# Output projection of batch 0 inside the attention, routing of batch 1 beside the second expert layer's first blocks

### What is the reference?

```
x = z + 0.5 * moe(layernorm(z))            # 8 experts, top 2, 128 -> 512 -> 128, exact gelu
x = x + attention(layernorm(x))            # 16 heads of 64, softmax(q k^T / 8) v, then @ fco_w + fco_b
x = x + 0.5 * moe(layernorm(x))

moe(x):  logits = x @ gate_w;  top_w, top_idx = top_k(logits, 2);  top_w = softmax(top_w)
         out = sum over the two experts of top_w * (gelu(x @ w1[e] + b1[e]) @ w2[e] + b2[e])
```

### What was edited?

The eight tiles of batch 0 are projected between heads 16 and 17 (numbered from 0), where `early_project` first waits for the work of head 16 to end. The layer norm, the transposes, the router, the slot numbers and the weights of batch 0 stand at the first steps of heads 24 to 31, which are now written out instead of looped; four of the 16 scatters of batch 0 stand in the last head. After the attention come the projection of batch 1, twelve scatters on GpSimd beside it, and the blocks of batch 0, in which the last transposes, the logits, the router and the slots of batch 1 stand as asides after blocks 1 to 9. `early_xh` and `early_xl` are new tiles, and the transposes and products of the projection use other PSUM banks; `router_views` gives the router's scratch an offset for each part.

```diff
@@ -245,7 +253,10 @@
         DVE_SPLITS = (2, 10, 13)
 
 
-        STATS_AT, ROOT_AT, TURN_AT = (2, 4, 6), (3, 5, 7), (4, 6)
+        ROOTS_IN, NORMS_IN, TURNS_IN, LOGITS_IN, ROUTER_IN, GAP_IN, COUNT_IN = 24, 25, (26, 27), 28, (28, 29), 30, 31
+        ALONE = 24
+        SCATTER_AT = (8, 10, 12, 14)
...
@@ -283,19 +316,23 @@
 
             return duo[(c + k) % 2]
 
-        def run_heads(eng, head):
+        def run_heads(eng, head, between):
 
             head(0, 0, (0, 0, 0, 0))
             head(1, 1, (0, 0, 0, 0))
-            for b in range(BATCH):
-                if b > 0:
-                    head(b * H, 0, (b - 1, b, b, b))
-                    head(b * H + 1, 1, (b, b, b, b))
-                with eng.Fori(b * H // 2 + 1, (b + 1) * H // 2 - 1) as p:
-                    head(2 * p, 0, (b, b, b, b))
-                    head(2 * p + 1, 1, (b, b, b, b))
-                head((b + 1) * H - 2, 0, (b, b, b, b + 1))
-                head((b + 1) * H - 1, 1, (b, b, b + 1, b + 1), last=b == BATCH - 1)
+            with eng.Fori(1, H // 2 - 1) as p:
+                head(2 * p, 0, (0, 0, 0, 0))
+                head(2 * p + 1, 1, (0, 0, 0, 0))
+            head(H - 2, 0, (0, 0, 0, 1))
+            head(H - 1, 1, (0, 0, 1, 1))
+            head(H, 0, (0, 1, 1, 1))
+            between()
+            head(H + 1, 1, (1, 1, 1, 1))
+            with eng.Fori(H // 2 + 1, ALONE // 2) as p:
+                head(2 * p, 0, (1, 1, 1, 1))
+                head(2 * p + 1, 1, (1, 1, 1, 1))
+            for h in range(ALONE, NH):
+                head(h, h % 2, (1, 1, 1, 1), last=h == NH - 1)
 
...
@@ -379,7 +416,7 @@
                 if i == 1:
                     sp.wait_ge(w2l_ready, 4)
                 if i == PARTS:
-                    sp.wait_ge(o_turned, 2 * NT)
+                    sp.wait_ge(o_turned, NT)
                 for g in range(NG):
                     n = min(GB, NB - g * GB)
@@ -409,7 +446,7 @@
                                  fco_w.rearrange("(k p) e -> p k e", p=P)).then_inc(obias_in, 16)
                 for part in range(PARTS):
                     for g in range(NG):
-                        if part == 0 and g == 3:
+                        if part == 0 and g == (3, 9)[k]:
                             load_blocks(PARTS * k + 1)
                         store_y(PARTS * k + part, g)
...
             def head(h, i, b, last=False):
                 for s in range(STEPS):
+                    if s == 0 and isinstance(h, int) and h == NORMS_IN:
+                        for g in range(2):
+                            ln_norm(2, g)
                     if s not in dve_splits(last):
                         pool.wait_ge(exp_done, STEPS * h + s + 1)
                         hi = prob[s % RING].bitcast(BF16).rearrange("p (n t) -> p n t", t=2)[:, :, 1]
                         pool.tensor_tensor(plow[s % RING], prob[s % RING], hi, ALU.subtract).then_inc(plow_pool, 1)
-
-            run_heads(pool, head)
-
-            for g in range(2):
-                ln_norm(2, g)
-            scatter(2)
+                    if last and s in SCATTER_AT:
+                        if s == SCATTER_AT[0]:
+                            pool.wait_ge(slot_ready, 3)
+                        scatter_tile(2, SCATTER_AT.index(s) // PICKS, SCATTER_AT.index(s) % PICKS)
+
+            run_heads(pool, head, lambda: None)
+
+            for n in range(len(SCATTER_AT), PT * PICKS):
+                scatter_tile(2, n // PICKS, n % PICKS)
             scatter(3)
             gather(2)
...
@@ -702,34 +750,39 @@
                     act.wait_ge(st_done, STEPS * h + s + 1)
                     wait(act, pv_done, STEPS * h + s + 1 - RING)
                     act.activation(prob[s % RING], bank[2 + s % 2][:, :], ACT.Exp, scale=SCALE).then_inc(exp_done, 1)
+                    if s == 0 and isinstance(h, int):
+                        if h == ROOTS_IN:
+                            for g in range(2):
+                                ln_root(2, g)
+                        if h in TURNS_IN:
+                            ln_high(2, TURNS_IN.index(h))
+                        if h == GAP_IN:
+                            gap_exp(2)
                     if e == QHI_STEP:
                         query_high(u_, h, c, i, b)
 
             for u_ in (-3, -2, -1):
                 query_high(u_, u_ // 2, u_ % 2, u_ // 2 % 2, (0, 0, 0, 0))
-            run_heads(act, head)
-
-
             def turned_high(n, i):
                 for c in range(2):
                     act.wait_ge(o_turned, 2 * n + c + 1)
                     wait(act, o_done, n - 1)
-                    act.activation(oh[i][:, c * TGW:(c + 1) * TGW], bank[2 * i + c][:, :], ACT.Copy).then_inc(oh_ready, 1)
-
-            for p in range(NT // 2):
-                for i in range(2):
-                    turned_high(2 * p + i, i)
-                if p in ROOT_AT:
-                    ln_root(2, ROOT_AT.index(p))
-                if p in TURN_AT:
-                    ln_high(2, TURN_AT.index(p))
+                    act.activation(oh[i][:, c * TGW:(c + 1) * TGW], turned_bank(i, c), ACT.Copy).then_inc(oh_ready, 1)
+
+            def project_batch(b):
+
+                for n in range(b * JB, (b + 1) * JB):
+                    turned_high(n, n % 2)
+
+            run_heads(act, head, lambda: project_batch(0))
+            act.wait_ge(wcol_ready, 6)
+            project_batch(1)
+            ln_root(2, 2)
             ln_root(2, TG - 1)
-            gap_exp(2)
-            ln_high(2, TG - 2)
-            ln_high(2, TG - 1)
+            ln_high(2, 2)
+            blocks(2, aside=((1, lambda: ln_high(2, TG - 1)),))
+            blocks(3)
             gap_exp(3)
-            blocks(2)
-            blocks(3)
 
 
         @block.tensor
...
@@ -864,8 +918,8 @@
                     pe.wait_ge(w1l_ready, FB)
                     pe.wait_ge(brow_split, 2)
                 pe.wait_ge(wcol_ready, 2 * i + 2)
-                if i % PARTS == 0:
-                    pe.wait_ge(xl_ready, 2 * TG * (i // PARTS) + TG)
+                if i == 0:
+                    pe.wait_ge(xl_ready, TG)
                 turn_blocks(i, 0)
                 turn_blocks(i, 1)
                 for b in range(NB + 2):
@@ -1057,6 +1111,13 @@
                 c, j = divmod(s, JB)
                 if j == 0:
                     wait(pe, head_ready, HALVES * h + c - 1)
+                    if c == 0 and isinstance(h, int):
+                        if h in TURNS_IN:
+                            pe.wait_ge(xl_ready, 2 * TG + TURNS_IN.index(h) + 1)
+                        if h == LOGITS_IN:
+                            pe.wait_ge(logit_read, 3)
+                        if h == COUNT_IN:
+                            pe.wait_ge(slot_ready, 3)
                 pe.wait_ge(*split_count(h, s))
                 hi = prob[s % RING].bitcast(BF16).rearrange("p (n t) -> p n t", t=2)[:, :, 1]
                 for t in range(TPG):
@@ -1075,6 +1136,15 @@
                     c, e = divmod(s, STEPS // HALVES)
                     u_ = HALVES * h + c
                     scores(h, i, b[1], s)
+                    if s == 0 and isinstance(h, int):
+                        if h in TURNS_IN + (LOGITS_IN, COUNT_IN):
+                            pe.wait_ge(head_ready, HALVES * h - 1)
+                        if h in TURNS_IN:
+                            turn_ln(2, TURNS_IN.index(h))
+                        if h == LOGITS_IN:
+                            logits(2)
+                        if h == COUNT_IN:
+                            count(2)
                     if e in TILES_AT:
                         for n in range(2):
...
             def turn_heads(n, i):
                 wait(pe, ol_ready, 2 * n - 2)
-                if n == 0:
-                    pe.wait_ge(head_ready, UNITS)
                 for c in range(2):
...
@@ -1120,28 +1182,39 @@
                 pe.wait_ge(ol_ready, 2 * n + 2)
                 for c in range(PAIRS):
                     b = slice(c * P, (c + 1) * P)
-                    mm3(bank[4 + i][:, 0:D], oh[i][:, b], ol[i][:, b], fo_h[:, b], fo_l[:, b], start=(c == 0),
+                    mm3(out_bank(i), oh[i][:, b], ol[i][:, b], fo_h[:, b], fo_l[:, b], start=(c == 0),
                         stop=(c == PAIRS - 1), inc=o_done if c == PAIRS - 1 else None)
 
-            def out_pair(p, last=False):
-                turn_heads(2 * p + 1, 1)
-                project(2 * p, 0)
-                if not last:
-                    turn_heads(2 * p + 2, 0)
-                project(2 * p + 1, 1)
-
-            turn_heads(0, 0)
-            for p in range(NT // 2):
-                out_pair(p, last=p == NT // 2 - 1)
-                if p in TURN_AT:
-                    turn_ln(2, TURN_AT.index(p))
-            logits(2)
-            count(2)
-            turn_ln(2, TG - 2)
-            turn_ln(2, TG - 1)
-            logits(3)
-            count(3)
-            blocks(2)
+            def project_batch(b):
+
+                first = b * JB
```

(192 more changed lines are left out.)

10 lines of the change are left out of this document (2 added, 8 removed).

### What does the profiler show before the change?

The page is one execution under the profiler, slowest core; times in us unless marked ns, Lnnn a source line. Parts: engine busy times, 40 slices in busy tenths (PEclk is TensorE's granted clock), DMA queues, the critical chain, the costliest instruction groups (busy, mean ns, idle before and its releaser), DMA issues.

```text
span 950.1 us, 30730 instructions
## 1 busy us (share of the span) xinstructions
PE 802.4 (84%) x11729; PEld 551.3 (58%) x11729; DVE 682.6 (72%) x1184; ACT 535.1 (56%) x1007; POOL 609.1 (64%) x589
## 2 busy tenths in 40 slices
PE   1179997269999999999999999999999996099960
PEld 1179996125555555555555555555555786099960
DVE  6845467578788888888878888888887677345552
ACT  2366464146666666666666666666666543066730
POOL 3870244518888888888888888888888411750714
PEclk9999898579999999999999999999999997589985
DMA  9643121000000000000000000000000000142222
GB/s 255 181 148 99 40 67 51 20 0 3 3 2 0 0 0 0 0 0 1 2 3 3 3 1 0 0 0 0 0 0 2 2 2 2 63 141 79 75 68 57
DMA packets 50957, 32.59 MB, mean 34 GB/s; under 512 B 5448, under 2 KB 48624, under 8 KB 50880
## 3 DMA queue, kind: packets, MB, share of 16 engines
q1 hardware_dynamic: 46784, 23.10, 8.9%
q0 software_dynamic: 4096, 8.40, 2.9%
HBM read 17.00 MB, written 14.42 MB: 33 GB/s over the span
## 4 chain that ended last, share of the span: by engine, by line
PE 80%; POOL 7%; DVE 6%; issue 3%; DMA 2%; ACT 2%; POOLq 0%; ACTq 0%; SPq 0%; DVEq 0%
PE bank L1053 12%; PE bank L1052 12%; PE bank L1065 8%; PE duo L1040 7%; PE bank L1067 7%; PE bank L1069 7%; POOL sorted_in L472 4%; POOL heads L485 3%; PE bank L832 3%; PE bank L740 2%; PE bank L739 2%; PE bank L741 2%; PE duo L1018 2%; PE duo L1019 1%; PE bank L1115 1%
## 5 line engine op out<-in xcount | busy, mean ns | idle before, releaser
L1456 DVE TENSOR_REDUCE tilemax<-duo 128x1 f16<-128x1024 f32 x256 | 301.5, 1221 | 54.8 <-PE duo L1040 53.9
L526 POOL TENSOR_TENSOR work<-work 128x512 f16<-128x512 f32 x190 | 213.5, 1137 | 41.4 <-ACT work L704 41.4
L704 ACT ACTIVATE work<-bank 128x512 f32<-128x512 f32 x256 | 152.8, 597 | 94.4 <-PE bank L1053 94.4
L1053 PE MATMUL bank<-work,keys_h 128*128 128x512 f16 x512 | 194.2, 379 | 0.0
L1052 PE MATMUL bank<-work,uk 128*128 128x512 f16 x512 | 193.9, 379 | 0.0
L526 POOL TENSOR_TENSOR plow<-xl 128x512 f16<-128x512 f32 x126 | 142.4, 1152 | 45.0 <-ACT xl L704 45.0
L485 POOL DMA_INDIRECT heads<-sorted_out,slot x64 | 64.8, 1013 | 130.1 <-DMA sorted_out<-work 111.8
L1065 PEld LDWEIGHTS bank<-work 128*128 128x128 bf16 x1024 | 95.7, 97 | 44.5 <-issue 21.3
L1065 PE MATMUL bank<-work 128*128 128x65 f16 x1024 | 120.7, 193 | 0.0
L1067 PE MATMUL bank<-work 128*128 128x64 f16 x1024 | 120.7, 195 | 0.0
L1069 PE MATMUL bank<-work 128*128 128x65 f16 x1024 | 119.4, 191 | 0.0
(11 more groups left out here) (229 smaller groups left out, 2374.4 us busy)
## 6 DMA issues: line engine op xcount, KB each, us to landing
heads<-sorted_in SPq DMA_DIRECT2D x44, 128.0 KB, 2.5
sorted_out<-work SPq DMA_DIRECT2D x44, 128.0 KB, 1.9
heads<-ffn_w SPq DMA_DIRECT2D x8, 512.0 KB, 7.3
sorted_in<-work SPq DMA_DIRECT2D x24, 128.0 KB, 2.1
x<-attn_z SPq DMA_DIRECT2D x4, 256.0 KB, 4.4
sorted_in<-heads,slot POOLq DMA_INDIRECT x64, 2.2
heads<-sorted_out,slot POOLq DMA_INDIRECT x64, 2.5
work<-maxrows SPq DMA_DIRECT2D x64, 1.0 KB
```

Of the source, the lines that this page charges most:

```text
L526: pool.tensor_tensor(plow[s % RING], prob[s % RING], hi, ALU.subtract).then_inc(plow_pool, 1)
L704: act.activation(prob[s % RING], bank[2 + s % 2][:, :], ACT.Exp, scale=SCALE).then_inc(exp_done, 1)
L1053: pe.matmul(bank[2 + s % 2][:, :], keys_h[:, k], q2[i][:, t], start=False, stop=True).then_inc(st_done, 1)
L1456: dve.tensor_reduce(tilemax[c][:, n:n + 1], extra(c, n + n // 2), AX.X, ALU.max).then_inc(smax_red, 1)
```

### How long did it take before?

| | us |
|---|---|
| time, median of 3 runs (949.52 to 951.66) | 950.32 |
| time of the profiled execution | 951.85 |
| its span | 950.1 |

### What happened to the run time?

The edit cost 0.82% of the run time.

The kernel became slower: 957.25 us as the median of 4 runs (956.89 to 958.51), against 949.92 us (4 runs, 947.82 to 951.66) for the kernel before. The ratio is 1.0082, 95% interval 1.006 to 1.0103. The forecast was 930 us, so the sign was wrong too. The profiled execution has a span of 955.8 us, 5.7 us more than before.

A forecast was written before the change was run, and what follows sets the result against it. A serial chain of 80.6 us between last normalisation and first expert block was taken as the bound; 30.5 us longer attention plus 28 behind it make 58.5, gaining 22, less 2: 930 us, 919 to 942 in eight of ten cases.

The forecast's parts named there:

- the sign: Whole kernel: faster by over 0.2% at chance 0.93, within 0.2% at 0.02, slower at 0.05.
- What goes behind the attention: Last normalisation to first expert block: 80.6 us becomes 28, from eight tiles 17.8, start and norm 5.7, last group's norm 4.5.
- The pause for the projection of batch 0: Projection inside the attention, pipeline drained for it: eight tiles 17.8 us, with start and refill 23.5 us.
- The side work in heads 24 to 31: Norms, logits and router there: 3.3 us TensorE work, part of two table loads, a few VectorE waits; 7 us.
- The blocks of batch 0: First expert part, 44.0 us before: full clock saves 4, asides cost 4, second part starts after about 46 us.
- the late scatter: Batch 1's slots come about 20 us into the blocks; scatter, landing, load and split take 26 more; 2 us go back.
- the 4 us forecast from the warm clock: Blocks of batch 0, 44.0 us before, lose some 4 us at a full clock.
- The strongest way to a slower kernel: Heads 24 to 31 lose 12 us more, refill 5 more, batch 1's scatter delays its blocks 7 more: 954 us.
- the refill: Refilling the drained attention pipeline after batch 0's projection: inside the 23.5 us; 5 more in the slower case.
- what the forecast priced at 7, 4 and 2 us: Side work in heads 24 to 31: 7 us; asides in batch 0's blocks: 4; later start of the second part: 2.

### Why was the prediction wrong?

The measured outcome is that the change made the kernel slower by 7.3 us (949.92 to 957.25), where a gain of 20 was forecast. The main cause is the side work of batch 0, that is its layer norm, transposes and routing, inside heads 24 to 31 of the attention. That stage was bounded by TensorE without a single gap (120.0 of 120 us busy between 610 and 730 us in the kernel before), and small chains between engines stop TensorE there. With that work left out, and all else in place, the kernel took 937.2 us, 20.1 us less. The second cause is the routing of batch 1 beside the first expert blocks, worth 10.6 us. With both left out the time was 926.5 us.

- **What goes behind the attention: right.** The forecast said that 80.6 us between the last normalisation and the first expert block would shrink to 28. On the same bounds the trace gives 31, since the projection of batch 1, the norms and the start of the blocks stand in it as described. The scatter of batch 0 disappeared beside the projection.
- **The pause for the projection of batch 0: right, a little too dear.** Forecast 23.5 us, measured 20.3 (37.26 us instead of 16.96 from one head to the next).
- **The side work in heads 24 to 31: the step that failed.** The forecast priced it at 7 us: 3.3 us of TensorE work, part of two table loads, "a few waits for VectorE". It measured 22.5 us, the difference that leaving it out made in these heads. TensorE's work was about right: transposes 2 x 0.66 us, logits 0.97 and the count 0.4 in the chain of waits, 2.7 us. The waits were not: TensorE was idle for 14.8 us more with the side work than without it. Beside TensorE's work the sum had 3.7 us left for waits, and no term for a wait for GpSimd, whose norms it names. What is left of the 22.5 us, some 5, is by an estimate for the most part a lower clock behind the two longest waits (granted 0.54 and 0.57 there). Every engine here runs one program in order, and so the side work also delays what the attention's own pipeline needs from that engine:
  - GpSimd's eight norms in a row (659.2 to 665.6 us) held back the low halves that TensorE's values wait for. The time from one head's end to the next grew from 17.02 to 24.86 us there, of which 5.65 go when the norms are spread. TensorE ran dry, and its granted clock fell to 0.54: matmuls of `L1106` took 0.43 us of the chain instead of 0.22. With the same norms spread over two heads, one at every fourth step, the kernel took 5.3 us less.
  - TensorE comes to step 0 of a head 1.3 us before VectorE has normalised the first half of the head before, and the transposes, the logits and the count each waited for that. With these parts moved to step 2 the waits are gone, and the kernel took 3.7 us less.
  - The second pick of the router put 3.7 us of small VectorE operations ahead of the row maxima, and TensorE waited 3.0 us for those. The two table loads made it wait 1.6 us. Both were seen in the trace and in no run by themselves.
  - The four scatters in the last head had no term either. They remain when the side work is left out: that head takes 9.75 us instead of 7.21, and the chain of waits goes through three of them, 1.25 to 1.30 us each. So 2.5 us are probably theirs; no run took them away.
- **The blocks of batch 0: the second mis-sized term.** Forecast 46 us, with 2 lost to the late scatter; measured 52.8. VectorE had the slots of batch 1 ready 25 us after the first block, not 20, since its asides wait their turn among the blocks and hold TensorE up meanwhile. The scatter, the load and the start of the second part took 28 us more, 26 were forecast. With the routing of batch 1 left out, the first part took 43.8 us, as long as the 44.0 before, so the 4 us forecast from the warm clock did not come either. They were too many to begin with: before, the granted clock was 0.72 over the first 8.9 us of these blocks, some 2.5 us by an estimate from these two numbers. And it was again below full, 0.89 over the first 15.7 us, after TensorE had been idle for nearly 5 us in the layer norm inside the projection (0.11 us busy from 815 to 820 us) and for another 2.3 us from 826 to 832 us.
- **The strongest way to a slower kernel was named and was in the main the right one**, small chains in heads 24 to 31 that cost 12 us more, 5 for the refill, and 7 for a late scatter of batch 1; it was given too little weight. Its price was 954 us, and 957 were measured, but the terms came out otherwise: heads 23 to 31 cost 18 us more than the 7 forecast, the first part 7 more, and the pause 3 less instead of 5 more. That the total came so near is partly luck.

Without both pieces of work the kernel took 23.2 us less than before. That this lies close to the 20 forecast for the whole is chance, since that run leaves out what the forecast priced at 7, 4 and 2 us; by its own terms it should have gained 33. The traces of the two kernels differ by 24.6 us. Most of what is missing lies in the first part (44.2 us, where the clock was to save 4) and in the stretch behind the attention (3.3 us more than forecast).

As for the clock: the Trainium skill, in "TensorE: Matmul & The Clock Gate", section "What's actually happening", has two levels of TensorE's clock, 1.2 and 2.4 GHz, the lower one after idling. The trace agrees: behind the gap the granted clock of a stretch was 0.54 and the same matmul took 0.43 us instead of 0.22. In the chain of waits of the changed kernel (start, length, engine, tile, line), ahead of the gap and behind it:

```profile
655.58 0.22 PE bank L1106
...
667.59 0.43 PE bank L1106
```

The stretch behind the router's second pick, the idle stretch in the layer norm inside the projection, and the first blocks of batch 0 (stretch, length; busy us of PE, PEld, DVE, ACT, POOL; granted PE clock, DMA share, GB/s):

```profile
744.00:748.00 4.00, 3.35 (x32) 2.02 (x33) 3.06 (x4) 1.31 (x3) 0.00 (x0) 0.57 0.00 0
```

```profile
815.00:820.00 5.00, 0.11 (x1) 0.02 (x1) 2.62 (x9) 2.28 (x4) 0.00 (x0) 0.93 0.82 243
```

```profile
828.30:844.00 15.70, 15.70 (x256) 15.46 (x257) 8.15 (x21) 9.87 (x20) 0.00 (x0) 0.89 0.07 20
```

That the side work's cost has a second part, a lower clock behind a longer wait, was not in the forecast.

### What carries over to other kernels?

An engine's slack per period does not say that side work is free: on engines that run in order, ask which operation of the main pipeline stands behind each piece, and how far ahead of it the bounding engine can run (here the values' five steps, some 5.3 us of a head's 16 steps in 17 us, did not cover 6.4 us of norms). Break side work into pieces smaller than that lead and place each one where its inputs are long done: the same instructions in other places gave 947.4 instead of 957.3 us. If work can be hidden only by pushing the start of a serial chain back (the slots, scatter and load of batch 1), find out when its last input is really done among the other work, and add the chain's full length to that: here the start came 25 us after the first block instead of 20, and 28 us of chain followed it.

### What did the runs show of the hardware?

VectorE's small operations became up to five times longer beside GpSimd's elementwise work. These are four of the router's operations in the attention, in the changed kernel's timeline, and the GpSimd subtraction beside the last of them (start, length, engine, line, operation):

```profile
740.00 0.27 DVE L1350 TENSOR_TENSOR work<-work,top 128x64 f32<-128x64 f32 x1
740.30 0.96 DVE L1352 TENSOR_TENSOR work<-work,falling 128x64 f32<-128x64 f32 x1
741.30 0.22 DVE L1353 TENSOR_REDUCE first<-work 128x8 f32<-128x64 f32 x1
...
742.38 1.08 DVE L1361 TENSOR_TENSOR chosen<-work 128x64 f16<-128x64 f32 x1
```

```profile
742.34 1.04 POOL L571 TENSOR_TENSOR work<-work 128x512 f16<-128x512 f32 x1 [0.16 <-ACT work L752]
```

In the kernel before, where GpSimd had no elementwise work at that point, the operation that writes `chosen` took 0.22 us each of four times. Here it ended at 743.46 us, within 0.1 us of the end of the GpSimd subtraction. The operation of 0.96 us ended at 741.26, as close behind another subtraction (740.15 for 1.04 us). The reduction between them, with one input, kept its 0.22 us while GpSimd was busy. The Trainium skill, in "SBUF — State Buffer", section "Who interferes with whom", says that a VectorE instruction with two inputs in SBUF contends with a GpSimd instruction that reads SBUF; this trace agrees, at 1.08 against 0.22 us. It is one more reason why work moved beside a busy GpSimd was dearer than its durations before the change.
